# Linear attention and a binary convolution on one core: images as units, paired 64-row tiles, one DMA transpose an image

**Profiler page.** One profiled execution on the slowest core, in us unless ns is written; L12 is line 12 of the kernel. 1 busy time (PEld: TensorE's weight loads), 2 busy tenths in 40 slices (PEclk: granted clock), 3 DMA queues, 4 the chain that ended last, 5 costly groups with the idle time before them and its releaser, 6 DMA issues.

```text
span 96.3 us, 1989 instructions
## 1 busy us (share of the span) xinstructions
PE 78.8 (82%) x737; PEld 45.4 (47%) x739; DVE 59.5 (62%) x111; ACT 56.4 (59%) x110; POOL 41.3 (43%) x53
## 2 busy tenths in 40 slices
PE   4998999999997999999999999999999998100000
PEld 4933434268573456564667557757554444100000
DVE  4818887957399309356691797469715397479500
ACT  2336857888898468087792808859014394299000
POOL 6998380292395442080693671948000000016400
PEclk9999999999999999999999999999999999955555
DMA  2999013104200213560033190806201804406892
GB/s 34 314 333 358 4 58 112 44 19 127 76 0 0 65 46 114 101 117 3 0 124 95 39 181 19 199 7 146 71 7 37 181 17 106 102 0 183 256 322 111
DMA packets 8972, 9.93 MB, mean 103 GB/s; under 512 B 5654, under 2 KB 5970, under 8 KB 8964
## 3 DMA queue, kind: packets, MB, share of 16 engines
q1 hardware_dynamic: 7764, 8.51, 32.4%
q0 software_dynamic: 336, 1.05, 3.4%
q10 hardware_dynamic: 864, 0.26, 1.1%
HBM read 2.51 MB, written 2.10 MB: 48 GB/s over the span
## 4 chain that ended last, share of the span: by engine, by line
PE 72%; DVE 12%; ACT 4%; issue 4%; ACTq 1%; POOLq 1%; POOL 1%; DVEq 0%
PE ps L808 8%; PE ps L822 8%; PE ps L809 7%; PE ps L719 6%; PE ps L895 5%; PE ps L906 4%; PE ps L831 4%; PE ps L773 4%; PE ps L876 4%; DVE mx L562 4%; PE ps L946 3%; PE ps L851 3%; PE ps L858 3%; PE ps L837 2%; PE ps L762 2%
## 5 line engine op out<-in xcount | busy, mean ns | idle before, releaser
L567 DVE TENSOR_REDUCE mxp<-ps 128x2 bf16<-128x1024 f32 x12 | 14.7, 1224 | 13.8 <-PE ps L773 13.7
L421 ACT ACTIVATE E<-ps 128x512 f32<-128x512 f32 x32 | 17.7, 595 | 3.4 <-PE ps L809 3.2
L808 PE MATMUL ps<-wk_max,S 128*128 128x256 bf16 x64 | 15.2, 275 | 0.0
L328 POOL TENSOR_TENSOR E_lo<-E 128x512 bf16<-128x512 f32 x11 | 12.5, 1162 | 6.2 <-ACT E L421 6.2
L809 PE MATMUL ps<-wk_lo,S 128*128 128x256 bf16 x64 | 15.1, 273 | 0.0
L333 POOL DMA_DIRECT2D out<-OUT x3 | 1.8, 604 | 20.1 <-DVE OUT L709 20.1
L298 POOL TENSOR_TENSOR x_lo<-XN,x_hi 128x512 bf16<-128x512 f32 x8 | 9.2, 1157 | 2.1 <-DVE x_hi L552 2.0
L287 POOL CAST x_hi<-XN 128x512 bf16<-128x512 f32 x6 | 3.7, 611 | 13.4 <-DVE XN L546 13.4
L719 PE MATMUL ps<-X,center_mat 128*128 128x512 f32 x16 | 8.8, 654 | 0.6 <-DVE XN L546 0.6
L350 ACT ACTIVATE sq<-ps 128x512 f32<-128x512 f32 x8 | 4.8, 601 | 7.6 <-PE ps L719 7.6
L633 DVE SCALAR_TENSOR_TENSOR X<-XN,vec,ps 128x1024 f32<-128x1024 f32 (+1 forms) x5 | 5.2, 1066 | 5.4 <-PE ps L876 5.4
(11 more groups left out here) (131 smaller groups left out, 147.0 us busy)
## 6 DMA issues: line engine op xcount, KB each, us to landing
X<-in_x SPq DMA_DIRECT2D x3, 512.0 KB, 5.0
X<-X SPq DMA_DIRECT2D x4, 256.0 KB, 3.5
X<-X SPq DMA_DIRECT2D x8, 128.0 KB, 2.4
S<-x_hi SPq DMA_DIRECT2D x7, 126.0 KB
S<-x_lo SPq DMA_DIRECT2D x7, 126.0 KB
out<-OUT SPq DMA_DIRECT2D x3, 256.0 KB, 4.0
out<-OUT POOLq DMA_DIRECT2D x3, 256.0 KB, 4.6
X<-in_x SPq DMA_DIRECT2D x2, 256.0 KB, 3.8
```

The source lines that it names most:

```text
L328: nc.gpsimd.tensor_tensor(e_lo, e, e_hi, ALU.subtract).then_inc(elo_pool, 1)
L421: nc.scalar.activation(E[:, b % 2, 2 * g:2 * g + 2, :].rearrange("p k j -> p (k j)"), kt_ps[g % 2], ACT.Exp).then_inc(exp_ready, 1)
L567: nc.vector.tensor_reduce(mxp[:, h, :, t], k_ps, AX.X, ALU.max).then_inc(max_ready, 1)
L808: nc.tensor.matmul(dst, chunk, wk_max[:, b % 2, :], start=True, stop=False)
```

**Old kernel.**

| | before |
|---|---|
| median of 3 runs | 98.81 us (98.32 to 98.94) |
| the profiled execution's own time | 98.27 us |
| its span | 96.3 us |
| PE busy | 78.8 us (82%) |
| DVE busy | 59.5 us (62%) |
| ACT busy | 56.4 us (59%) |
| POOL busy | 41.3 us (43%) |
| PE on the chain that ended last | 72% of the span |
| mean granted TensorE clock | 0.937 |

**Task.**

```python
xn = (x - mean_c(x)) / sqrt(var_c(x) + 1e-5) * g + b      # over the 64 channels
q, k, v = split(w_qkv @ xn)                               # each 256 x 1024 an image
q = q * 32 ** -0.5
k = softmax(k, over the 1024 pixels)
context = einsum('bhcn,bhdn->bhcd', k, v)
x1 = w_out @ einsum('bhcd,bhcn->bhdn', context, q) + b_out + xn
y = conv3x3(sign(x1), sign(W))                            # padding 1, 64 -> 64
out = (y - mean(y)) / sqrt(var(y) + 1e-5) * gamma + beta + x1   # over images and pixels
```

**Modification.** A unit is one image, its upper 512 pixels on one partition half and its lower 512 on the other. The high and low parts lie in `xs[:, b, 0/1, :]`, and keys and the final application take three terms (high x high, high x low, low x high) with tiles of 64 rows, one on each partition half. All eight contexts take the bf16 form with one DMA transpose an image; `transpose_x` and its copies are gone. The high part is made by ACT, each row of maxima is added by DVE, the low parts of the exponentials are made for all images (25 by POOL, 7 by DVE). Keys write banks 4 and 5 at once for each group, where two groups alternated before. The variance is fp32 for all units. The orders of PE, ACT, DVE and POOL are written out as lists of calls. The diff, cut to its core:

```diff
 # SP queue
-                sp.dma_start(S[1:C, q * 2, :], x_hi[1:C, q, :]).then_inc(stacked[q], 16)
-                sp.dma_start(S[C + 1:P, q * 2 + 1, :], x_hi[C + 1:P, q, :]).then_inc(stacked[q], 16)
...
+            def zero_low_rows(b):
+                sp.wait_ge(lo_ready, b + 1)
+                for h in two:
+                    sp.dma_start(xs[h * C:h * C + 1, b, 1, :], zero_rows[h:h + 1, :]).then_inc(lo_zeroed[b], 16)
+            def transpose_image(b):
+                wait_hi(sp, b)
+                sp.wait_ge(lo_zeroed[b], 32)
+                sp.dma_start_transpose(XTS[:, b].rearrange("p e k c -> p (e k) c"),
+                                       xs[:, b].rearrange("p e n -> p (e n)")).then_inc(transposed[b], 16)
+            def pair_up(b):
+                q, d = b // 2, b % 2
+                sp.wait_ge(scaled, b + 1)
+                for h in two:
+                    sp.dma_start(XP[half(d), q, h * BANK:(h + 1) * BANK], XN[half(h), b, :]).then_inc(paired[q], 16)
+            for b in range(B):
+                zero_low_rows(b)
+                if b:
+                    pair_up(b - 1)
+                transpose_image(b)
 # POOL
+            split_lo(0)
+            split_lo(1)
+            split_lo(2)
+            low_exp(0, 0)
+            low_exp(0, 1)
+            low_exp(0, 2)
+            low_exp(0, 3)
+            split_lo(3)
+            low_exp(1, 0)
...
 # ACT
+            def split_hi(b):
+                act.wait_ge(scaled, b + 1)
+                nc.scalar.activation(xs[:, b, 0, :], XN[:, b, :], ACT.Identity, bias=MINUS, scale=KEEP
+                                     ).then_inc(hi_ready, 1)
+            def exp(b, g, h):
+                act.wait_ge(kt_ready, b * GROUPS + g + 1)
+                if b >= 2:
+                    act.wait_ge(d_done, b - 1)
+                nc.scalar.activation(e_bank(E, b, g, h), ps[:, 4 + h, :], ACT.Exp).then_inc(exp_ready, 1)
 # DVE
+            def max_row(b):
+                dve.wait_ge(row_done, b + 1)
+                if b >= 2:
+                    dve.wait_ge(kt_ready, GROUPS * (b - 1))
+                nc.vector.scalar_tensor_tensor(wk_max[:, b % 2, :], row_ps, ROW, wk_hi[:], op0=ALU.mult, op1=ALU.add
+                                               ).then_inc(wkm_ready, 1)
 # PE
+            def center(b):
...
+                for h in two:
+                    last = nc.tensor.matmul(pc(b)[half(h)], center_mat[half(1 - h), :], X[half(1 - h), b, :],
+                                            start=True, stop=True)
+            def variance(b):
...
+                for h in two:
+                    last = nc.tensor.matmul(pv[half(h)], mean_mat[half(h), 0:C], sq[half(h), b % 2, :],
+                                            start=True, stop=True)
+            def keys(b, g):
+                if g == 0:
+                    pe.wait_ge(wkm_ready, b + 1)
+                    pe.wait_ge(lo_zeroed[b], 32)
...
+                if b + g:
+                    pe.wait_ge(exp_ready, b * BANKS_OF_E + g * HALVES)
+                for k in two:
+                    token = slice((2 * g + k) * P, (2 * g + k + 1) * P)
+                    for i, (weights, e) in enumerate(((wk_max[:, b % 2, :], 0), (wk_lo[:], 0), (wk_hi[:], 1))):
+                        for h in two:
+                            last = nc.tensor.matmul(ps[:, 4 + h, k * HID:(k + 1) * HID], xs[half(h), b, e, token],
+                                                    weights[half(h), :], start=(i == 0), stop=(i == 2))
+                last.then_inc(kt_ready, 1)
             def context(b):
...
+                pe.wait_ge(exp_ready, (b + 1) * BANKS_OF_E)
+                pe.wait_ge(transposed[b], 16)
...
+                for k in range(CPB):
+                    for h in two:
+                        for e in two:
+                            nc.tensor.matmul(d_ps(b)[half(e)], XTS[:, b, e, k, half(h)], E[:, b % 2, h, k, :].bitcast(bf16)[:, 1::2],
+                                             start=(k + h == 0), stop=False)
+                on_pool, on_dve = low_done(b)
+                pe.wait_ge(elo_pool, on_pool)
+                if on_dve:
+                    pe.wait_ge(elo_dve, on_dve)
+                for k in range(CPB):
+                    for h in two:
+                        last = nc.tensor.matmul(d_ps(b)[half(h)], XTS[:, b, 0, k, half(h)], E_lo[:, b % 2, h, k, :],
+                                                start=False, stop=(k == CPB - 1))
             def apply_matrix(q):
...
+                for i, (m, e) in enumerate(((0, 0), (1, 0), (0, 1))):
+                    for d in two:
+                        for h in two:
+                            b = 2 * q + d
+                            last = nc.tensor.matmul(f_ps[q][half(d), h * BANK:(h + 1) * BANK], MM[half(h), b, m, :],
+                                                    xs[half(h), b, e, :], start=(i == 0), stop=(i == 2))
 # the order of PE, its middle
+            context(1)
+            make_row(3)
+            keys(2, 1)
+            max_keys(4, 0)
+            center(7)
+            project(1)
+            keys(3, 0)
+            max_keys(4, 1)
+            variance(7)
+            context(2)
+            keys(3, 1)
+            project(2)
+            make_row(4)
+            matrix(0)
+            keys(4, 0)
+            max_keys(5, 0)
+            context(3)
+            max_keys(5, 1)
+            keys(4, 1)
```

More of the change, by code:

```diff
@@ L201, in images, with low_done, e_bank @@
             return t[:, part[0]:part[-1] + 1, :].rearrange("p b n -> p (b n)")
[L203 to L206, removed]
+        def low_done(b):
+            return sum(POOL_LOWS[:b + 1]), (b + 1) * BANKS_OF_E - sum(POOL_LOWS[:b + 1])
+        def e_bank(t, b, g, h):
+            return t[:, b % 2, h, 2 * g:2 * g + 2, :].rearrange("p k j -> p (k j)")
         block = ctx.enter_context(nc.Block())
@@ L211, in _, with load @@
         def _(sp):
-            for h in range(HALVES):
-                sp.dma_start(X[:, 0, h * BANK:(h + 1) * BANK], x_d[0, :, h * BANK:(h + 1) * BANK]
-                             ).then_inc(x_loaded[h], 16)
+            def load(b):
+                for g in two:
+                    sp.dma_start(X[half(1 - g), b, :], x_d[b, g]).then_inc(x_loaded[b], 16)
+            load(0)
+            load(1)
             for i, v in enumerate((ln_g, ln_b)):
@@ L272, in _ @@
                                     pattern=[[-1, P]], channel_multiplier=1).then_inc(ident_ready, 1)
[L274 to L292, removed]
@@ L305, in _, with split_lo @@
[L305 to L315, removed]
+            nc.gpsimd.memset(zero_rows[:], 0.0).then_inc(rows_zeroed, 1)
+            def split_lo(b):
+                wait_hi(pool, b)
+                nc.gpsimd.tensor_tensor(xs[:, b, 1, :], XN[:, b, :], xs[:, b, 0, :], ALU.subtract
+                                        ).then_inc(lo_ready, 1)
@@ L356, in inverse_std @@
-            def inverse_std(n):
-                act.wait_ge(lnv_ready, n + 1)
-                if n >= 2:
-                    act.wait_ge(scaled, n - 1)
-                nc.scalar.activation(rstd[:, n % 2, :], lnv[:, n % 2, :], ACT.Exp, scale=-0.5).then_inc(rstd_ready, 1)
-            def keep_xt(n):
-                q, h = n // HALVES, n % HALVES
-                act.wait_ge(xt_done, n + 1)
-                src = xt_ps.rearrange("p (k d c) -> p k d c", d=2, c=C)
-                for d in two:
-                    last = nc.scalar.copy(XT[:, 2 * q + d, h * CPB:(h + 1) * CPB, 1:C], src[:, :, d, 1:C])
-                last.then_inc(xt_act, 1)
@@ new lines, in log_var, with inverse_std @@
+            def log_var(b):
+                act.wait_ge(var_done, b + 1)
+                if b >= 2:
+                    act.wait_ge(rstd_ready, b - 1)
+                nc.scalar.activation(lnv[:, b % 2, :], pv, ACT.Ln, bias=eps[:, 0:1]
+                                     ).then_inc(lnv_ready, 1)
+            def inverse_std(b):
+                act.wait_ge(lnv_ready, b + 1)
+                if b >= 2:
+                    act.wait_ge(scaled, b - 1)
+                nc.scalar.activation(rstd[:, b % 2, :], lnv[:, b % 2, :], ACT.Exp, scale=-0.5).then_inc(rstd_ready, 1)
@@ L473, in _, with keep_first, keep_second @@
-            signs(1, 0, 2)
-            keep_pt(LAST - 1)
-            keep_pt(LAST)
+            def keep_first():
+                act.wait_ge(conv_done, 1)
+                nc.scalar.copy(Y[:], ps[:, 0, :]).then_inc(y_ready, 1)
+            def keep_second():
+                act.wait_ge(conv_done, 1)
+                nc.scalar.activation(images(OUT, ACT_STATS), images(ps, ACT_STATS), ACT.Copy, accum_out=ACC_SUM
+                                     ).then_inc(st_act, 1)
+            act.wait_ge(dve_const, 1)
@@ new lines, in _ @@
+            act.wait_ge(rows_masked, 8)
+            square(0)
+            keep_query_value()
+            square(1)
+            log_var(0)
+            inverse_std(0)
+            log_var(1)
```

(252 more changed lines are left out.)

684 lines of the change are left out of this document (250 added, 434 removed).

**Forecast.** The prediction took the matrix engine to bound the kernel from about 15 to 81 us. Its terms summed to 7.5 us less, about 3 us of it lost again, giving 94.3 us, 90.5 to 99.5 in 8 of 10 cases.

**Effect.** Faster: a run takes 4.3% less time than it did.

The kernel after takes 94.84 us, the median of 4 runs (94.02 to 95.86); the kernel before took 98.69 us beside it (98.32 to 98.94). The ratio is 0.957, 95% interval 0.950 to 0.964: faster by 4.3%. The profiled execution took 94.02 us with a span of 92.2 us, 4.1 us less than the span of before. Half of the executions of the kernel after, and some of most of its variants, took some 1.5 us longer than the rest; the ratios leave those out, the medians don't.

A forecast was written before the change was run, and what follows sets the result against it.

The forecast's parts named there:

- Matrix time is what counts there: From about 15 to 81 us, matrix time removed comes off the end as long as the other engines keep up.
- The keys, 3.7 us less by slots: Keys of all images, about 15 us: 12 slots an image instead of 16, a quarter less, 3.7 us.
- Contexts, 1.6 us less: Contexts of images 0 to 3 fall from 1.88 us to the split form's 1.47 us: 1.6 us less.
- transposes 2.2 us less: The matrix-engine transposes of images 0 to 3 go: 2.2 us less.
- maxima and application 1.5 us less: Maxima of the first images and the final application give about 1.5 us less matrix time.
- variance 1.5 us more: The last three variances go back from some 0.38 us to fp32's 0.9 us: 1.5 us more.
- About 3 us lost again: Of the 7.5 us saved, about 3 us are lost to waits on the scalar engine, GpSimd and DMA.
- first reason: Keys fill both banks and wait for both exponentials of the group before, 2 times 0.6 us on the scalar engine.
- The second reason: GpSimd makes 25 low parts of exponentials at 1.16 us, 29 us instead of 12.5; every context waits for them.
- the third reason: Every context also waits for a DMA chain of two steps; no separate size given.
- The rival, slower by single-buffered keys, GpSimd and a later start: GpSimd 5.8 us per early image, 1 us waiting per image, 8 us in all, later start: about 101 us; slower 0.18.

**Why the prediction was right, and where it was loose.**

The forecast was 94.3 us, faster with a chance of 0.72, in a range of 90.5 to 99.5 us; 94.84 us was measured, against 98.69 us before.

The main cause of the outcome is that the matrix engine, which is busy nearly all the time between the first keys and the end of the convolution, has 7.3 us less to do (78.8 us became 71.5 us), and that the largest part of this is keys in two 64-row tiles that run side by side. With the same 24 key matmuls an image made over all 128 rows, so that none can run beside another, the kernel took 104.91 us, 9.9 us more by the ratios: without the pairs the new form would have been slower than the kernel before.

**Matrix time is what counts there: right, and shown.** With 3.7 us of matmuls added in the contexts of the first four images, the time rose by 3.4 us. The forecast rested on slices of the page of before in which the matrix engine is busy nine tenths or more, and on a chain of waits that stays on it.

**The keys, 3.7 us less by slots: the pace was right.** The forecast counted 16 slots of 256 columns becoming 12. The trace has a full-height matmul every 0.11 us before and a pair every 0.11 us after, 8 x 4 x 0.11 = 3.5 us. It took the pairing from a pair of 64-row tiles in the old trace (512 columns where the keys have 256), 0.32 us against 0.56 us for two on the same rows. That was a row worth looking for: it settled the biggest term of the sum. The Trainium skill, in TensorEngine Tiling (Array Packing), section Tiling Modes, says that tiles operate independently and can load weights and multiply in parallel; the 0.66 to 0.84 us of a group of 12 key matmuls against 1.31 to 1.47 us over all rows agree with it.

**Contexts, 1.6 us less, transposes 2.2 us less, maxima and application 1.5 us less, variance 1.5 us more: about right.** A context of the first four images went from 1.88 us to 1.03 + 0.46 us. The matmuls for the maxima fell from 7.09 to 6.21 us of busy time and those of the application from 4.17 to 3.32 us, 1.7 us together. A variance costs 1.0 us after against 0.38 us in the last three units before, 1.9 us for three. The forecast did not count that rows of maxima are now made over all 128 output partitions, 2.28 us of busy time against 1.38 us. The sum of the terms, 7.5 us, stands against 7.3 us of busy time less.

**About 3 us lost again: right in size, wrong in its first reason, so partly luck.** 3.2 us are lost: 2.2 us of new idle time of the matrix engine between the first keys and the end of the convolution, and 1.4 us before the first keys, which come 1.1 us later though the engine has 0.3 us less to do before them; the tail has 0.3 us less. The later start was not in the forecast's sum. The step that failed is "the keys now fill both banks and wait for both exponentials of the group before, 2 times 0.6 us": the trace has the keys waiting for exponentials twice, 0.4 us in all, and with most exponentials cut from 0.59 to 0.36 us the time did not fall (ratio 0.961 against 0.957). The second reason, the low parts, is worth about 1 us: with 24 of 32 of them left out, the kernel took 93.38 us, 0.8 us less by the ratios, with 1.1 us less idle time of the matrix engine. The DMA chain, the third reason, ended no wait of the matrix engine after the first keys. The longest wait, 1.0 us, was in no reason: the last part of the convolution waits for the last signs, which wait for the last addition on the vector engine, where the kernel before had no gap. No run changed this place. With two other positions mended, the parameter loads in the start and the signs at 57 us, the kernel took 94.76 us, not to be told from 94.84 us, and the engine waited for a maximum instead. What remains open is which combination of list positions would win the idle time back.

**The rival, slower by single-buffered keys, GpSimd and a later start: not met.** Early images did not cost 1 us of waiting each: from 20 to 40 us the matrix engine is busy all of the time, 20.00 of 20.00 us. The start is later, by 1.1 us. That such a loss is possible is shown by the contexts of the new form put alone into the old order, 109.71 us instead of 98.82 us: the matrix engine waited 7.0 us for low parts on the vector engine and 2.9 us for a normalisation behind them. So this part of the gain depends on where the lists put the low parts, which the forecast took as a risk; how much the new lists bring by themselves was not measured, and the removed contexts and transposes were priced only by adding the same amount of matrix time back.

**What to carry to other kernels.**

Where one engine is busy nine tenths of a long stretch, count the slots of the change at the pace of the trace, not by busy time or by the mean length of an instruction, and look in the old trace for one pair of the shape that the new form relies on. Then take something off for waits (here 3.2 of 7.3 us), but don't trust a reason for them: shortening the very instruction that a gap is put down to gave nothing here, because another engine's result was due within 0.12 us of it. Read from the trace what else the waiting instruction needs, and when that was ready, before a gap is put down to one cause. A part that frees the bottleneck by adding work elsewhere is hard to try by itself in an old hand-made order, as the 109.71 us show; adding the removed time back in the new kernel is the cleaner test.

**What the runs showed that was not expected.**

Matmuls of the two partition halves that stand three places apart in the text still started together (two at 32.58 us, two at 32.70 us, two at 32.81 us), at the full pace of a pair every 0.11 us. Whether the engine or something between the text and the engine does this was not tried; no run here shows that adjacency of the two tiles matters.

In the trial of the new contexts in the old order (109.71 us), a gap of 2.9 us of the matrix engine was followed by a granted clock of 0.69 between 31 and 35 us and 0.85 between 35 and 38 us, from 1.00 before, that is partly at 1.2 and partly at 2.4 GHz; a context's high matmuls took 1.73 us there against 1.01 us later. A wait on a bottleneck engine was paid twice, once as idle time and once as slower work. The Trainium skill, TensorE: Matmul & The Clock Gate, Part 1: The HAM clock gate, ties the clock to how busy the engine has been; this trace agrees. The shorter gaps of the kernel after left the clock alone: from 40 to 45 us its matrix engine was busy 3.88 of 5.00 us, at a granted clock of 1.00.

The start is not the same in every profiled execution, though the same matmuls stand there: the first four centring matmuls took 1.08 us in the kernel after and in the one with two positions mended, and 1.97 us in the kernels with all-row keys, with one half's keys behind the other's and with the low parts of two images. The first keys started at 18.0 to 18.3 us in the former and at 19.5 to 20.0 us in the latter. All of them show a granted clock of 1.00 there, and the cause is open; the cost of a later start can't be read from one execution alone.
